# Projection from high and low parts, coefficient products moved to the start, constant products in each step

### What does this kernel compute?

```python
emb = tok_table[x] + seg_table[mask] + pos_table[:128]
h = layernorm(emb) * gamma + beta                 # eps 1e-5
y = layernorm(h)
q, k, v = (y @ A @ B for A, B in ((qA, qB), (kA, kB), (vA, vB)))   # rank 48
q, k = rope(q), rope(k)
att = softmax(causal(q @ k.T / sqrt(32)))
h = h + (att @ v) @ o_w
# feed-forward, with weights masked by sums over 9 pairs (alpha_e, alpha_r)
C0, c0b, C1, c1b = mixed_coeffs(alpha_e, alpha_r)
y = layernorm(h)
h = h + gelu_tanh(y @ (w_fc * C0).T + b_fc * c0b) @ (w_proj * C1).T + b_proj * c1b
```

### What was edited?

The projection now takes both operands in high and low fp32r parts: wqkv gets a high part (ScalarE's copy) and a low part (VectorE's subtraction), and so does x1T in each step; the fifth transposed block falls away. Each half of the projection is five products of 288 columns. The first three coefficient products run between the folding groups, the other eight behind the first projection, over three banks. The prefills move from ScalarE to VectorE, and come later. The mixing rows are computed on VectorE before the segment rows, and their high part before the rotary tables are spread. Steps 3 to 16 get five constant matmuls before the second transposes. For t < 0, the gathers stand behind GpSimd's statistics.

```diff
-WARM_START, WARM_FOLD, WARM_COEF = 26, 4, 1
-COEF_INSIDE = {0: range(0, 4)}
-COEF_STEPS = {0: range(4, 9), 1: range(9, NCOEF)}
-PREFILL = {TOKENS - 1: 0, TOKENS: 1, TOKENS + 2: 2}
+WARM_START, WARM_FOLD, WARM_STEP = 26, 3, 5
+EARLY_COEFS = 3
+PREFILL = {TOKENS: 0, SCORE: 1, SCORE + 3: 2}
...
-        ps_c = [ps_ow, ps_pv]
+        ps_c = [ps_ow, ps_pv, ps_x]
...
-                act.copy(wqkv[:, w], ps_w[n][:, 0:(2 - n % 2) * D]).then_inc(wqkv_done, 1)
+                act.copy(wqkv["hi"][:, w], ps_w[n][:, 0:(2 - n % 2) * D]).then_inc(wqkv_hi, 1)
...
-                for n in (*COEF_STEPS.get(t - 1, ()), *COEF_INSIDE.get(t, ())):
-                    coefficients_out(n)
+                if t == PROJ:
+                    for n in range(NCOEF):
+                        coefficients_out(n)
...
-                    act.copy(x1T[:, :], ps_v[:, 0:XC * T]).then_inc(x1_done, 1)
+                    act.copy(x1T[:, 0:2 * T], ps_v[:, 0:2 * T]).then_inc(x1_hi, 1)
...
+                if is_row(t, TOKENS):
+
+                    b = t - TOKENS
+                    dve.wait_ge(x1_hi, b + 1)
+                    dve.tensor_tensor(x1T[:, 2 * T:3 * T], ps_v[:, 0:T], x1T[:, 0:T].bitcast(fp32), ALU.subtract)
+                    dve.tensor_tensor(x1T[0:64, T:2 * T], ps_v[64:128, T:2 * T], x1T[64:128, T:2 * T].bitcast(fp32),
+                                      ALU.subtract).then_inc(x1_done, 1)
...
+            def fold_low_parts():
+
+                for n in range(4):
+                    w = slice(n // 2 * 3 * D + n % 2 * 2 * D, n // 2 * 3 * D + (2 + n % 2) * D)
+                    dve.wait_ge(wqkv_hi, n + 1)
+                    dve.tensor_tensor(wqkv["lo"][:, w], ps_w[n][:, 0:(2 - n % 2) * D],
+                                      wqkv["hi"][:, w].bitcast(fp32), ALU.subtract).then_inc(wqkv_lo, 1)
...
-                if t == STAT0:
-                    mix_rows()
-                if t == TOKENS:
+                if t == EMBED:
                     mix_low_part()
+                if t == NORM0:
+                    fold_low_parts()
+                if t in PREFILL:
+                    prefill(PREFILL[t])
...
                 keep_busy(WARM_FOLD)
+                if n >= 1:
+                    coefficients(n - 1)
...
                     pe.wait_ge(x1_done, b + 1)
+                    x1_chunk = lambda part, k, r: x1T[:, r * T:(r + 1) * T]
                     for i in range(2):
-                        pe.matmul(qkv[:, i * QKV:(i + 1) * QKV], x1T[:, 0:T], wqkv[:, i * QKV:(i + 1) * QKV],
-                                  start=True, stop=False, skip_group_check=True)
-                    for i in range(2):
-                        rows, k = slice(64 * i, 64 * (i + 1)), 2 - i
-                        mm = pe.matmul(qkv[:, i * QKV:(i + 1) * QKV], x1T[rows, k * T:(k + 1) * T],
-                                       wqkv[rows, 3 * D + i * QKV:3 * D + (i + 1) * QKV],
-                                       start=False, stop=True, skip_group_check=True)
-                    mm.then_inc(qkv_ps, 2)
-                for n in COEF_INSIDE.get(t, ()):
-                    coefficients(n)
-                    keep_busy(WARM_COEF)
+                        split_matmul(qkv[:, i * QKV:(i + 1) * QKV], x1_chunk, lambda part, k, r:
+                                     wqkv[part][:, 3 * k * D + i * QKV:3 * k * D + (i + 1) * QKV])\
+                            .then_inc(qkv_ps, 1)
+                if t == PROJ:
+                    for n in range(EARLY_COEFS, NCOEF):
+                        coefficients(n)
...
                     b = t - TOKENS2
+                    if is_row(t, SCORE):
+                        for _ in range(WARM_STEP):
+                            pe.matmul(ps_x[:, 0:WARM], warm_sb[:, 0:128], warm_sb[:, :], start=True, stop=True)
                     pe.wait_ge(x2_norm, b + 1)
...
-                    mm = pe.transpose(ps_v[0:64, 2 * T:3 * T], H[:, b * D + 128:(b + 1) * D], ident[:, :])
...
                     pe.wait_ge(qk_done, b + 1)
                     if b >= 1:
                         pe.wait_ge(qkT_done, b)
+                    else:
+                        pe.wait_ge(coef_done, NCOEF)
```

More of the change, by code:

```diff
@@ L104, in lm_layer @@
         proj_mean = sb("proj_mean", [RANK, 3])
-        wqkv = sb("wqkv", [128, 2 * 3 * D])
+        wqkv = {"hi": sb("wqkv_hi", [128, 2 * 3 * D], f32r), "lo": sb("wqkv_lo", [128, 2 * 3 * D], f32r)}
         wo_sb = sb("wo_sb", [KH, 2 * D])
@@ L140, in lm_layer @@
         nbias = [sb(f"nbias{i}", [T, 1]) for i in range(2)]
-        x1T = sb("x1T", [128, XC * T])
+        x1T = sb("x1T", [128, XC * T], f32r)
         cos_part = sb("cos_part", [T, 2 * D])
@@ L199, in lm_layer @@
         wqkv_ps = sem("wqkv_ps")
-        wqkv_done = sem("wqkv_done")
+        wqkv_hi = sem("wqkv_hi")
+        wqkv_lo = sem("wqkv_lo")
         w_hi = sem("w_hi")
@@ L225, in lm_layer @@
         x1T_ps = sem("x1T_ps")
+        x1_hi = sem("x1_hi")
         x1_done = sem("x1_done")
@@ L368, in step @@
                                        halves(cos_part), halves(sin_part), ALU.add).then_inc(qk_done, 1)
-                if AHEAD <= t - GATHER < B:
+                if t >= PROJ and AHEAD <= t - GATHER < B:
                     b = t - GATHER
@@ L385, in step @@
                     inv_std(0, b)
+                if t < PROJ and AHEAD <= t - GATHER < B:
+                    b = t - GATHER
+                    pool.wait_ge(prefilled, (b - AHEAD) // 4 + 1)
+                    gather(b, ALU.add)
                 if is_row(t, SCORE):
@@ L425, in _ @@
             act.dma_start(pos_rope_sb[:, :], pos_rope).then_inc(pos_in, 16)
+            act.wait_ge(mixing_in, 16)
+            act.copy(m_out_r[:, :], m_out_sb).then_inc(mix_hi, 1)
+            act.wait_ge(pool_c, 6)
+            act.copy(ones_r[:, :], ones9[:, :]).then_inc(mix_hi, 1)
+            act.wait_ge(proj_done, 1)
+            centred = projA[:, :].rearrange("p (w n) -> p w n", w=3)
+            act.copy(centred[:, :, D:CW], centred[:, :, 128:D]).then_inc(proj_done, 1)
+            act.wait_ge(mix_done, 3)
+            act.copy(mix_part["hi"][:, :], mix[:, :]).then_inc(mix_hi, 1)
             act.wait_ge(pos_in, 16)
@@ L431, in _ @@
                 act.copy(dst[:, :, n % 2], src.unsqueeze(2).to_broadcast([T, 2, HEADS, HD // 2])).then_inc(rope_in, 1)
[L432 to L438, removed]
             for n in range(4):
@@ L462, in coefficients_out @@
                     dst, first, w = coef_b[:, :], 0, D
-                act.copy(dst, ps_c[n % 2][:, first:first + w]).then_inc(coef_done, 1)
+                act.copy(dst, ps_c[n % 3][:, first:first + w]).then_inc(coef_done, 1)
             def exponentials(b, slots):
@@ L544, in between @@
             def between(t):
-                if t in PREFILL:
-                    prefill(PREFILL[t])
                 for n in SPLIT_STEPS.get(t, ()):
@@ L578, in _ @@
                               proj_mean[:, :].unsqueeze(2).to_broadcast([RANK, 3, D]), ALU.subtract).then_inc(proj_done, 1)
+            dve.wait_ge(mixing_in, 16)
+            dve.tensor_scalar(mix[:, 2:2 + D], m_in_sb[:, 0:D], alphas[:, 0:1], alphas[:, 1:2],
+                              ALU.mult, ALU.mult).then_inc(mix_done, 1)
+            dve.tensor_scalar(mix[:, 2 + D:MW], m_in_sb[:, 128:D], alphas[:, 0:1], alphas[:, 1:2],
+                              ALU.mult, ALU.mult).then_inc(mix_done, 1)
+            dve.tensor_tensor(mix[:, 0:2], alphas[:, 0:1].to_broadcast([NC9, 2]),
+                              alphas[:, 1:2].to_broadcast([NC9, 2]), ALU.mult).then_inc(mix_done, 1)
             dve.wait_ge(ids_in, 16)
@@ L587, in _, with prefill @@
             dve.wait_ge(seg_done, 3)
[L589 to L597, removed]
+            def prefill(n):
+                i = AHEAD + 4 * n
+                dve.tensor_copy(H[:, i * D:(i + 4) * D].rearrange("p (b d) -> p b d", d=D),
+                                pos_sb[:, :].unsqueeze(1).to_broadcast([T, 4, D])).then_inc(prefilled, 1)
             def step(t):
@@ L786, in _, with coefficients @@
         def _(pe):
+            def coefficients(n):
+                if n >= 3:
+                    pe.wait_ge(coef_done, n - 2)
+                else:
+                    pe.wait_ge(mix_hi, 3)
+                    pe.wait_ge(mix_lo, 1)
+                dst = ps_c[n % 3]
+                for i, part in enumerate(("hi", "lo")):
+                    x, ends = mix_part[part], dict(start=(i == 0), stop=(i == 1))
+                    if n < N0:
+                        k, half = n // 2, n % 2
+                        mm = pe.matmul(dst[:, 0:HID // 2], x[:, 2 + k * 128:2 + (k + 1) * 128],
+                                       m_out_r[:, half * HID // 2:(half + 1) * HID // 2], **ends)
+                    elif n < N0 + HC:
+                        m = n - N0
+                        mm = pe.matmul(dst[:, 0:D + 2], m_out_r[:, m * 128:(m + 1) * 128],
+                                       x[:, 0:2 + D], **ends)
+                    else:
```

(12 more changed lines are left out.)

### What did one profiled run look like?

One profiled execution on the slowest core, in us unless ns is written; L12 is line 12 of the kernel. 1 busy time (PEld: TensorE's weight loads), 2 busy tenths in 40 slices (PEclk: granted clock), 3 DMA queues, 4 the chain that ended last, 5 costly groups with the idle time before them and its releaser, 6 DMA issues.

```text
span 208.2 us, 4009 instructions
## 1 busy us (share of the span) xinstructions
PE 188.5 (91%) x1301; PEld 135.3 (65%) x1301; DVE 142.2 (68%) x384; ACT 116.4 (56%) x366; POOL 104.4 (50%) x187
## 2 busy tenths in 40 slices
PE   7988967999899999999999898869889999999874
PEld 5745634566566656665666566548568998989774
DVE  3777061578877977797778676854488688587762
ACT  2556255368766966786687579875862322232100
POOL 7668162557777787768743947764232104003300
PEclk9999597699999999999999999999999999999999
DMA  5275101011011101110100000000000002020021
GB/s 159 77 205 134 15 2 19 0 20 24 1 21 19 19 6 19 19 20 2 19 3 0 5 3 0 0 0 3 0 0 3 2 2 76 0 79 0 0 94 57
DMA packets 6502, 5.86 MB, mean 28 GB/s; under 512 B 841, under 2 KB 6105, under 8 KB 6482
## 3 DMA queue, kind: packets, MB, share of 16 engines
q1 hardware_dynamic: 4194, 3.65, 5.9%
q0 software_dynamic: 1920, 1.57, 5.1%
q10 hardware_dynamic: 368, 0.39, 0.7%
HBM read 4.03 MB, written 1.57 MB: 27 GB/s over the span
## 4 chain that ended last, share of the span: by engine, by line
PE 44%; ACT 16%; POOL 15%; DVE 13%; issue 10%; POOLq 0%; DVEq 0%; ACTq 0%
POOL rstd L342 8%; PE ps_qkv L843 7%; PE ps_s L970 6%; PE ps_x L843 4%; PE ps_s L792 4%; ACT x L541 4%; PE ps_qkv L861 3%; POOL ve L340 3%; PE ps_s L972 3%; ACT p L468 3%; DVE oT L646 2%; ACT v_sb L487 2%; PE ps_pv L970 2%; POOL nbias L402 2%; ACT x2T L497 2%
## 5 line engine op out<-in xcount | busy, mean ns | idle before, releaser
L468 ACT ACTIVATE p<-ps_s,nmax 128x128 f32<-128x128 f32 x96 | 33.9, 380 | 0.0
L342 POOL TENSOR_TENSOR rstd<-ve,half_neg 128x1 f32<-128x1 f32 x48 | 28.4, 592 | 3.9 <-POOL ve L340 0.2
L610 DVE SCALAR_TENSOR_TENSOR cos_part<-ps_qkv,rstd,rope_sb 128x384 f32<-128x384 f32 x16 | 9.9, 617 | 25.9 <-PE ps_qkv L865 25.9
L417 POOL TENSOR_TENSOR H<-H,b 128x768 f32<-128x768 f32 x4 | 8.0, 2010 | 37.0 <-PE ps_pv L972 37.0
L329 POOL DMA_INDIRECT H<-in_tok_table,ids_seg_sb x16 | 24.2, 1512 | 4.4 <-issue 2.8
L367 POOL TENSOR_TENSOR qk<-cos_part,sin_part 128x384 f32<-128x384 f32 x16 | 16.0, 999 | 20.3 <-DVE sin_part L612 20.3
L970 PE MATMUL ps_s<-w_parts,hT_hi 128*128 128x384 f32 x72 | 21.9, 357 | 2.2 <-DVE hT_lo L741 1.3
L861 PE MATMUL ps_qkv<-wqkv,x1T 128*128 128x288 f32 x64 | 20.6, 448 | 2.2 <-ACT coef_b L463 1.4
L541 ACT ACTIVATE x<-H,nbias,rstd 128x192 f32<-128x192 f32 x16 | 8.8, 547 | 23.8 <-POOL nbias L402 23.8
L741 DVE TENSOR_TENSOR hT_lo<-h_act,hT_hi 128x512 fp32r<-128x512 f32 x24 | 21.2, 882 | 0.8
L468 ACT ACTIVATION_READ_ACCUMULATOR p<-ps_s,nmax 128x1 f32 x96 | 21.0, 219 | 0.0
(11 more groups left out here) (134 smaller groups left out, 446.4 us busy)
## 6 DMA issues: line engine op xcount, KB each, us to landing
out<-H SPq DMA_DIRECT2D x3, 384.0 KB, 2.6
w<-in_w_proj SPq DMA_DIRECT2D x1, 576.0 KB
rows_sb<-in_rows_in SPq DMA_DIRECT2D x2, 192.0 KB, 4.2
w<-in_w_fc SPq DMA_DIRECT2D x1, 384.0 KB
w<-in_w_fc SPq DMA_DIRECT2D x2, 192.0 KB
out<-H SPq DMA_DIRECT2D x4, 96.0 KB, 1.6
H<-in_tok_table,ids_seg_sb POOLq DMA_INDIRECT x16, 3.6
proj_sb<-in_qkv_low_rank ACTq DMA_DIRECT2D x2, 108.0 KB, 3.3
```

The lines of the kernel that those rows point to most:

```text
L342: pool.tensor_tensor(rstd[k][b % 2][:, :], ve[k][:, :], half_neg[:, :], ALU.pow)\
L468: e = act.activation(p[:, h * T:(h + 1) * T], s_bank[h // 2][:, (h % 2) * T:(h % 2 + 1) * T], ACT.Exp, bias=nmax[:, h:h + 1], accum_out=rs ...
```

### What were the times without the change?

| | |
|---|---|
| time, median of 3 runs | 210.48 us (210.35 to 213.78) |
| the profiled execution: its time, its span | 210.03 us, 208.2 us |
| busy: PE, PEld, DVE, ACT, POOL | 188.5, 135.3, 142.2, 116.4, 104.4 us |
| chain that ended last, by engine | PE 44%, ACT 16%, POOL 15%, DVE 13%, issue 10% |
| granted clock of TensorE, 20 to 26, 26 to 32, 32 to 38, 38 to 44 us | 0.50, 0.95, 0.62, 0.81 |
| granted clock in every stretch from 44 us on | 1.00 |
| projections of rows 0 to 3 start at | 13.32, 22.95, 33.99, 43.68 us |
| last projection (row 15) starts at | 130.8 us or shortly before |
| fp32r products of 512 columns (hidden layer) start at | 151.73, 151.96, 152.19 us |

### What happened to the run time?

Slower: a run takes 3.2% more time than it did.

| | before | after |
|---|---|---|
| time, median (range, runs) | 210.82 us (210.35 to 213.78, 4) | 216.97 us (216.74 to 218.34, 4) |
| ratio to the kernel before | | 1.0324, 95% interval 1.0269 to 1.0379 |
| span of the profiled execution | 208.2 us | 214.8 us |
| busy: PE, DVE, ACT, POOL | 188.5, 142.2, 116.4, 104.4 us | 187.0, 153.7, 112.5, 106.7 us |

Executions of the kernel before come in two kinds, at about 210.5 us and, with a lower mean granted clock (0.935 against 0.941 to 0.965), at about 213.5 us; the ratio compares executions of the first kind.

A forecast was written before the change was run, and what follows sets the result against it. The prediction took the wait loop VectorE, GpSimd, ScalarE to bound the steps, not TensorE: 210.5 us + 7.4 (steps) - 4 (start) = 213.9 us, with 8 chances in 10 between 209 and 218 us.

The forecast's parts named there:

- The chain, and the pair's own price: VectorE to GpSimd to ScalarE loop: two added subtractions ahead of the aggregations lie on it, about 0.62 us a step.
- TensorE's part is slack: In the steps: the shorter projection (1.83 to about 1.4 us) and five constant products lie in TensorE's slack.
- a drop within the steps: Case of the clock dropping within the steps: the time would pass 218 us; no separate chance given.
- The step grows by the pair's 0.62 us alone: Each step of about 7.1 us grows by about 0.62 us, for VectorE's two added subtractions.
- Twelve steps of equal growth, +7.4 us: Steps 3 to 14, twelve in all, each grow by about 0.62 us, together +7.4 us.
- The start gives back 4 us: Start of the kernel: later folding against shorter steps 1 and 2, net about -4 us.
- the terms the forecast named: In the start: folding low parts costs some 2 us; steps 1 and 2 fall from 11.0 and 9.7 to about 8 us.

### Why the forecast had the direction and half the size

**The main cause.** The change gives VectorE two subtractions a step, and puts them ahead of the aggregations that release GpSimd, on a loop that runs from VectorE over GpSimd's statistics and ScalarE's normalisation back to VectorE. That loop sets the step, which grew from 7.10 to 7.95 us. The pair added alone to the kernel before made its step 7.96 us; the pair moved behind the aggregations, with all the rest of the change kept, gave 7.29 us and 209.83 us in all, against 216.97 with the change as it was and 210.82 before. From the projection of row 3 on, the profiled execution grew by 8.9 us, and the start gave back 2.3: together the 6.6 us of the spans, where 3.4 were forecast.

**The chain, and the pair's own price: right.** The forecast took 0.62 us a step from the second norm's pair of the same shape. The first subtraction started at 72.22 us and the aggregation behind it at 72.84, 0.62 us.

**TensorE's part is slack: right.** The forecast held that the projection and the constant products do not set the step. The projection went from 1.83 to 1.57 us (1.4 forecast), and TensorE waits 0.76 us for the normalised row behind its five constant products. Without them the kernel took 217.41 us, the same. The granted clock fell in some steps then (mean 0.96 between 60 and 140 us), and the time did not follow, while the forecast had feared over 218 us from a drop within the steps.

**The step grows by the pair's 0.62 us alone: wrong, a term was missing.** The forecast multiplied 0.62 us by the steps and put nothing for the phase in which the engines now meet. A regular step grew by 0.85 us. Of these, 0.22 us is GpSimd's rstd (the reciprocal standard deviation of a norm), which took 0.79 instead of 0.57 us. The shift by 0.62 us placed it 0.01 us behind the start of VectorE's embedding update; before, it started 0.03 us ahead of that update (71.96 and 71.99 us). With the update one place later in VectorE's order the rstd took 0.56 us, the step 7.73 us, and the span was 2.5 us shorter. The kernel before had shown it in a single step, where the rstd started 0.06 us behind the update and took 0.75 us (at 50.47 us). By the Trainium skill, "SBUF — State Buffer", section "Who interferes with whom", a VectorE instruction with two SBUF inputs contends with a GpSimd one that reads SBUF, and the one that starts first has the shared port while the other waits. The update reads two SBUF tiles, and for GpSimd the order of starts decided here as that page says. VectorE's side does not fit it: the update took 0.38 us when the rstd had started 0.03 us ahead of it, and 0.38 us when it was itself ahead.

**Twelve steps of equal growth, +7.4 us: wrong in its parts, and close by luck.** Seven regular steps grew by 0.85 us, 5.95 us in all; the two before them by 1.45 us, and the stretch from the projection of row 3 to the first normalised row by 0.94 us. The six from row 9 on, in which VectorE also mixes the feed-forward weights, grew by 0.53 us together, all of it in the first two. Fewer steps grew, and each by more. From the projection of row 3 to the end that makes +8.9 us, where +7.4 were forecast.

**The start gives back 4 us: too much.** It gave 2.3 us. The parts were close: the first projection came 2.6 us later (2 forecast), and steps 1 and 2 took 8.25 and 7.71 us (8 forecast) after 11.04 and 9.53. But the terms the forecast named add up to about -2.7 us (+2, -3.0 and -1.7), and it put down -4 without a term for the rest. That slip is 1.3 of the 3.2 us that were missing, the terms themselves another 0.4, and the growth of the steps the other 1.5.

**Open.** What the low clock costs in the start rests on one execution. The granted clock fell to 1.2 GHz within the stretch from 12 to 13 us, and the first projection took 2.76 us at it. With more constant products in the start the median was 217.95 us, and the clock fell in the profiled execution too; but one execution, whose mean granted clock was 0.992 instead of 0.951, took 212.68 us, 4.3 us less than the changed kernel. That speaks for a start that a held clock would shorten, and against one that VectorE and the copies bind; no trace shows where the time was saved. With the early coefficient products taken out of the folding the clock also fell before the first projection, and the kernel took 219.35 us: that projection waits for VectorE's low parts, so the time of folding on TensorE has 2 us of slack. Why the clock falls where it does is not shown.

### What carries over to other kernels?

Before an operation is added to an engine that is 68% busy, look at what stands behind it in that engine's order: its idle time is of no use if the next in line releases the loop that sets the step. Here the same two subtractions took 7 us more ahead of two short aggregations than behind them (216.97 and 209.83 us). Behind them they were not free either: the step was 7.29 us, against 7.10 in the kernel before, as a small GpSimd addition now started just behind the update. And when a stage shifts against another engine, read again which operations now start together; 0.04 us of phase was worth 0.22 us a step.

### What did the runs show of the hardware that was not expected?

- A GpSimd operation on one column can lose time to VectorE by phase alone: the rstd took 0.57 us when it started 0.03 or 0.14 us ahead of a two-input update of 192 columns, and 0.79 us when it started 0.01 us behind it; an addition that started 0.08 us behind it took 0.35 us instead of 0.18. Statistics of the same width, started at the same moment, cost the rstd nothing (0.56 us). The update is 0.38 us long, so the delay was part of its length, not all of it. What stayed the same is the end: in the changed kernel an rstd that started 0.14 us behind the update took 0.66 us and one that started 0.01 us behind it 0.79 us, and both ended 0.80 us behind the update's start. The addition likewise ended 0.42 to 0.43 us behind it, whether it started 0.08 us behind (0.35 us long) or 0.21 us (0.21 us long). An estimate from these rows: the first 0.13 to 0.15 us of the operation ran beside the update, and its rest only when the update was over.
- The granted clock did not follow TensorE's idle time simply. In the kernel with all coefficient products behind the first projection, TensorE was idle for 3.46 us from 10.7 us on, and the clock was still 1.00 between 12 and 14 us (0.61 from 14 to 16); in the changed kernel, busy throughout the stretch from 10 to 13 us, it fell within the last of these. The Trainium skill, "TensorE: Matmul & The Clock Gate", section "What's actually happening", has the clock set by how busy the engine has been recently; a busy share in the trace did not tell when it would fall here.
- A granted clock that fell in some steps (mean 0.96 between 60 and 140 us, without the constant products) cost nothing, and once it even helped: it delayed VectorE's update past the start of GpSimd's rstd, and the step took 7.72 instead of 7.95 us.
